# Attention outputs and row maxima sent through DRAM instead of TensorE transposes, in a fused FFN, attention, FFN kernel

## The chip, the cores and the metric

The kernel runs on one core of a Trainium2 chip, as one program. The metric is the device time of one execution in microseconds. The engines are TensorE (PE), VectorE (DVE), ScalarE (ACT), GpSimd (POOL) and SyncE (SP, which here only issues DMAs).

## What is computed

The input `x` is (4, 1024, 128) in float32: 4 batches of 1024 rows. Three residual blocks follow each other, cut here to what matters:

```python
x = x + 0.5 * ffn(layernorm(x))        # silu(x Wg) * (x Wu), then Wd; hidden width 384
x = x + attn(layernorm(x))             # 16 heads of width 8
x = x + 0.5 * ffn(layernorm(x))

qkv = einsum('bne,fe->bnf', x, qkv_w) + qkv_b        # q, k, v: (4, 1024, 16, 8)
scores = einsum('bnhd,bmhd->bhnm', q, k) / sqrt(8)
out = einsum('bhnm,bmhd->bnhd', softmax(scores), v).reshape(b, n, 128)
attn = einsum('bne,fe->bnf', out, out_w) + out_b
```

All data is float32; the products of the scores run on float32 split into an upper and a lower half.

## The kernel before

The 4096 rows are 32 tiles of 128, or 8 blocks of 512. **First stage:** for each block the first FFN, the second layer norm and the projections to q, k and v. The halves of q and k are stored to DRAM (`store_q`, `store_k`, `store_rows`) and read back stacked, 4 heads at a time, into `q_stack` and `k_stack` (`load_stacks`). **Attention:** 16 groups (4 heads of one batch), each in two halves of 512 queries. One half is called a unit, u = 0 to 31. A unit has 8 steps (s), one for each 128 keys, and a step has two half-steps. In each half-step PE issues one tile of scores for the row maxima (`scores_a`, L919, two matmuls into one of two pairs of banks, `ps_a`; they are for work 3 steps ahead, so for the next unit from s = 5 on), two tiles of transposed scores (`scores_b`, L937) and half of the product of the probabilities of the step before with v (`pv`, L950). DVE takes the row maxima, one `tensor_reduce` of 1024 columns for each half-step (L622). ACT takes the exponentials from three banks, `ps_b0`, `ps_b1` and `ps_m` (L527). At s = 0 PE does both halves of the last `pv` of the unit before in the first half-step (16 matmuls) and none in the second.

The maxima must be subtracted inside the matmul, so they are rows of `q_stack`. In step M_STEP = 5 PE transposes the 16 columns of `nmax` into `ps_m` (L988), DVE splits them into upper and lower halves (L631, L635), and four DMAs carry them to `q_stack` (`load_max`, L367); `scores_b` of the next unit waits for them at its first step (`m_loaded`). In step O_STEP = 0 ACT copies the outputs of the unit before to `o_sb` (`copy_o`, L514), PE transposes them into `ps_m` (L976, four instructions), and DVE takes 16 reciprocals a row (L644) and multiplies (L648) into `att`. Around both steps `third_blocked` and `plan_scores` keep `ps_m` free of scores, so that only two score banks are left.

**Tail:** in the last 11 steps there are no more maxima to compute. There `att` is transposed once more (L1036), copied (L713), projected (L1044), added to x (L719), and the third layer norm runs. **Last stage:** the second FFN, 8 blocks; its start also holds the last transposes and the last projection. Every engine runs its instructions in the order of the program; SP's DMAs too are issued in that order, and a wait on SP holds all DMAs behind it. `EARLY_MAX` puts twelve tiles of maxima into the first stage, in blocks 5 to 7; the first of them waits for the first stacks (`qk_loaded`).

Of the kernel before, what the change touches and what calls it, by code (L numbers as in the profile page):

```python
# [34 lines left out]
O_STEP = 0  # L35
M_STEP = 5
# [14 lines left out]
PROJ_STEPS = (1, 2, 4, 5, 6, 8, 9)  # L51
EARLY = TILES // 2
STD_STEP, XT_STEP = 5, 6
LAST = 2 * GROUPS - 1
WARM_UP = 24
# [10 lines left out]
EARLY_MAX = {(n, place): 4 * (n - 5) + place for n in (5, 6, 7) for place in range(4)}  # L66
# [12 lines left out]
V_ORDER += [(2, NBLK - 1), (3, 0), (3, 1)]  # L79
# [17 lines left out]
def third_blocked(u, s, k):  # L97


    i = GH * s + k  # L100
    if u == LAST and s >= XT_STEP - 1:
        return True
    return (u > 0 and GH * O_STEP + 2 <= i < GH * O_STEP + 7) or (u < LAST and GH * M_STEP - 1 <= i < GH * M_STEP + 4)


def plan_scores():

    plan, free, used, opened = {}, {}, [0, 0, 0], None  # L110
    for u in range(2 * GROUPS):
        for s in range(STEPS):
            for k in range(GH):
                i = GH * s + k
                if u > 0 and i == GH * O_STEP + 4:
                    free["outputs", u], opened = used[2], "outputs"
                if u < LAST and i == GH * M_STEP + 2:
                    free["maxima", u], opened = used[2], "maxima"
                banks = [0, 1] if third_blocked(u, s, k) else [0, 1, 2]
                bank = min(banks, key=lambda b: used[b])  # L120
                plan[u, s, k] = bank, used[bank], opened if bank == 2 else None
                if bank == 2:
                    opened = None
                used[bank] = GH * STEPS * u + i + 1
    return plan, free
# [13 lines left out]
def macaron(nc, x_in, wqkv_t, qk_b, v_b, wo_t, out_b, wg_t, wu_t, wd_t, out):  # L139
    with ExitStack() as ctx:  # L140
# [6 lines left out]
        def sem(name):  # L147
# [3 lines left out]
        q_scr = nc.dram_tensor("q_halves_scratch", [BATCH, HALVES, P // PAIRS, 2, PAIRS * UQ], F32).ap()  # L151
        k_scr = nc.dram_tensor("k_halves_scratch", [BATCH, HALVES + 1, P, SEQ], F32).ap()
# [33 lines left out]
        m_rows = sb("m_rows", [GH * BT, 2, HALVES, P], F32R)  # L186
        o_sb = sb("o_sb", [P, UQ], F32)
        o_inv = sb("o_inv", [P, BT, GH], F32)

        att = (parts[:].rearrange("p t i n r -> p (t i n r)").bitcast(F32)[:, 0:TILES * DIM]  # L190
               .rearrange("p (t d) -> p t d", d=DIM))
        consts = xn2[0:3, 0].rearrange("p t d -> p (t d)"), xn2[0:3, 1].rearrange("p t d -> p (t d)")
        attT = wi[:].rearrange("p w h -> p (w h)").bitcast(F32)[:, 0:2 * BLK].rearrange("p (n r) -> p n r", n=2)
# [20 lines left out]
        def attT_bank(n):  # L214
            return ps_a[1][:, n % 2, :] if n < NBLK - 1 else ps_m[:, :]

        def proj_bank(n):
            return ps_a[0][:, n % 2, :] if n < NBLK - 1 else ps_o[:, :]

        m_psum = ps_m[0:GH * BT, 0:P]  # L220
        o_psum = ps_m[:, :].rearrange("p (q h c) -> p q h c", q=BT, h=GH)


# [41 lines left out]
        m_transposed = sem("m_transposed")  # L265
        m_upper_done = sem("m_upper_done")
        m_rows_ready = sem("m_rows_ready")
        m_loaded = [[sem(f"m_loaded{half}_{j}") for j in range(2)] for half in range(2)]
# [4 lines left out]
        o_transposed = sem("o_transposed")  # L273
        inv_done = sem("inv_done")
        rows_written = sem("rows_written")

        bias_added = sem("bias_added")
        attT_done = sem("attT_done")
        attT_copied = sem("attT_copied")
# [5 lines left out]

        scores, third_free = plan_scores()

        @block.sync
        def _(sp):
# [70 lines left out]
            def load_max(v):  # L360
                g, half = v // 2, v % 2
                sp.wait_ge(m_rows_ready, v + 1)
                for j in (1, 0):
                    for i in range(HALVES):
                        row = TILE_ROWS * j + A_ROWS + i
                        dst = q_stack[row:row + 1, g % NBUF, half, :, :].bitcast(F32)
                        sp.dma_start(dst.rearrange("o a (t q) -> o (a t) q", t=BT),  # L367
                                     m_rows[PAIRS * BT * j:PAIRS * BT * (j + 1), half, i, :].bitcast(F32))\
                            .then_inc(m_loaded[half][j], 16)
# [4 lines left out]
            load_stacks(0)  # L374
            store_rows(1, GROUP_ROWS, P, stored)
# [6 lines left out]
            for g in range(GROUPS):  # L382
                load_max(2 * g + 1)
                if g + 2 < GROUPS:
                    if g > 0:
                        sp.wait_ge(s_ready, GH * STEPS * 2 * g)
                    load_stacks(g + 2)
                if g < GROUPS - 1:
                    load_max(2 * g + 2)

# [11 lines left out]
        def _(pool):  # L402
# [54 lines left out]

            rstd_of(3, 0, 0, EARLY)
            rstd_of(3, 1, EARLY, TILES)

        @block.scalar
        def _(act):

            def copy_xT(stage, n):
                i = T_INDEX[stage, n]
                act.wait_ge(xT_done, i + 1)
                act.copy((xT2 if stage == 2 else xT)[:, n % 2, :], ps_m[:, :]).then_inc(xT_copied, 1)  # L467
# [42 lines left out]
            def copy_o(u):  # L510
                act.wait_ge(pv_done, STEPS * (u + 1))
                if past(u):
                    act.wait_ge(o_transposed, u)
# [41 lines left out]
        def _(dve):  # L555
# [142 lines left out]
            for i in range(len(EARLY_MAX) + 1, LEAD_TILES):  # L698
                lead_max(i)
                if i == 14:  # L700
                    split_lower(NBLK - 2)
# [443 lines left out]
```

## Time and profile before

| | us |
|---|---|
| median of 3 runs | 872.35 (872.27 to 872.63) |
| the profiled execution | 872.26 |
| its span in the profile | 870.5 |

| engine | busy us | share of the span |
|---|---|---|
| PE | 856.8 | 98% |
| DVE | 746.9 | 86% |
| ACT | 635.0 | 73% |
| POOL | 66.8 | 8% |

Times in the rows are microseconds from the start of the span unless marked ns. A busy time of PE is modelled from the issue of its matmuls, so the distance between the starts of two matmuls says more than their durations. DVE and ACT instructions overlap a little with the next one (some 0.1 us), so here too the distance of starts is the price.

### The profile page before, as it was taken

The numbers are of one execution on the slowest core, as the hardware profiler recorded it, in microseconds if no ns is written. First come the engines' busy times: TensorE is split into PE (matmuls) and PEld (weight loads), VectorE is DVE, ScalarE is ACT, GpSimd is POOL, SyncE is SP. The second block draws the span as 40 slices with busy tenths as digits, with TensorE's granted clock in tenths as the row PEclk, the third lists the DMA queues.
The fourth block names the chain that finished last, engine by engine and source line by source line (L and its number), as shares of the span: only waits on it lengthen the run. The fifth ranks groups of instructions, "written<-read, shape, count | busy, mean of one in ns | idle before, by whom it ended". The sixth has DMA issues, their size and how long they took to land.

```text
span 870.5 us, 17873 instructions
## 1 busy us (share of the span) xinstructions
PE 856.8 (98%) x7228; PEld 380.7 (44%) x7228; DVE 746.9 (86%) x977; ACT 635.0 (73%) x1157; POOL 66.8 (8%) x116
## 2 busy tenths in 40 slices
PE   8989999999999999999999999999999999999998
PEld 6646553333333333333333333333333333355665
DVE  4766789999999999999999999999999999945543
ACT  2342338888888888888888888888888888866231
POOL 4763310000000000000000000000000000001100
PEclk9999999999999999999999999999999999999999
DMA  5133242110202020202020101102020200000011
GB/s 149 65 94 145 71 178 63 23 42 11 49 3 50 2 50 2 51 2 51 2 51 11 41 24 28 33 20 47 6 50 2 51 2 2 3 3 1 25 37 37
DMA packets 17389, 34.34 MB, mean 39 GB/s; under 512 B 3212, under 2 KB 10380, under 8 KB 15260
## 3 DMA queue, kind: packets, MB, share of 16 engines
q1 hardware_dynamic: 17308, 33.21, 14.3%
q8 instruction: 57, 0.93, 0.5%
q14 instruction: 24, 0.20, 0.1%
HBM read 19.79 MB, written 12.58 MB: 37 GB/s over the span
## 4 chain that ended last, share of the span: by engine, by line
PE 93%; DVE 2%; DMA 1%; POOL 1%; ACT 1%; SPq 1%; issue 1%; DVEq 0%; POOLq 0%
PE ps_a L919 37%; PE ps_o L950 32%; PE ps_o L823 4%; PE ps_b L937 3%; PE ps_a L810 3%; PE ps_a L814 3%; PE ps_m L976 2%; PE ps_b L814 1%; PE ps_b L810 1%; PE ps_b L840 1%; PE ps_m L806 1%; PE ps_a L1044 1%; ACT o_sb L514 1%; DMA k_stack<-k_halves_scratch 1%; PE ps_m L988 1%; POOL xn L424 1%
## 5 line engine op out<-in xcount | busy, mean ns | idle before, releaser
L622 DVE TENSOR_REDUCE nmax<-ps_a 128x1 f32<-128x1024 f32 x512 | 610.6, 1218 | 25.0 <-PE ps_a L919 24.7
L527 ACT ACTIVATE probs<-ps_b 128x512 f32<-128x512 f32 x769 | 430.7, 595 | 75.5 <-PE ps_b L937 44.3
L919 PE MATMUL ps_a<-k_stack,q_stack 33*128 33x512 f32 x1024 | 371.7, 444 | 3.7 <-DMA k_stack<-k_halves_scratch 3.6
L937 PE MATMUL ps_b<-q_stack,k_stack 35*128 35x512 f32 x769 | 312.8, 455 | 0.6 <-ACT probs L527 0.2
L950 PE MATMUL ps_o<-probs,v_all 128*9 128x256 f32 x4096 | 311.1, 381 | 0.0
L919 PEld LDWEIGHTS ps_a<-k_stack,q_stack 33*128 33x128 f32 x1024 | 150.2, 184 | 216.7 <-DVE nmax L622 136.0
L527 ACT ACTIVATE probs<-ps_m 128x512 f32<-128x512 f32 x255 | 151.6, 595 | 18.6 <-PE ps_m L937 3.9
L937 PEld LDWEIGHTS ps_b<-q_stack,k_stack 35*128 35x128 f32 x769 | 130.8, 184 | 16.7 <-ACT probs L527 11.4
L950 PEld LDWEIGHTS ps_o<-probs,v_all 128*9 128x9 f32 x4096 | 64.1, 88 | 160.2 <-issue 82.3
L937 PE MATMUL ps_m<-q_stack,k_stack 35*128 35x512 f32 x255 | 112.8, 442 | 0.0
L415 POOL TENSOR_SCALAR ln_b<-ln_a 128x4 f32<-128x4 f32 (+1 forms) x18 | 4.2, 234 | 740.8 <-DVE ln_a L573 740.8
L473 ACT ACTIVATE silu<-ps_a 128x512 f32<-128x512 f32 x31 | 18.5, 597 | 49.4 <-PE ps_a L810 48.4
L467 ACT COPY xT<-ps_m 128x512 f32<-128x512 f32 x24 | 14.1, 586 | 55.3 <-PE ps_m L806 55.3
L937 PEld LDWEIGHTS ps_m<-q_stack,k_stack 35*128 35x128 f32 x255 | 47.0, 184 | 1.4 <-issue 0.9
L823 PEld LDWEIGHTS ps_o<-w_down,hid 128*128 128x128 f32 x360 | 43.7, 197 | 6.8 <-issue 6.4
L823 PE MATMUL ps_o<-w_down,hid 128*128 128x128 f32 x360 | 44.6, 282 | 0.0
L598 DVE TENSOR_TENSOR hid<-ps_a,silu 128x512 f32<-128x512 f32 x31 | 21.4, 690 | 24.3 <-PE ps_a L814 19.4
L810 PE MATMUL ps_a<-xT,w_gate 128*128 128x512 f32 x62 | 32.3, 602 | 1.6 <-DVE hid L598 0.9
L814 PE MATMUL ps_a<-xT,w_up 128*128 128x512 f32 x62 | 31.7, 592 | 0.0
L603 DVE SCALAR_TENSOR_TENSOR x<-ps_o,x 128x512 f32<-128x512 f32 x15 | 10.4, 691 | 23.9 <-PE ps_o L823 23.9
L424 POOL TENSOR_SCALAR xn<-x,mean,rstd 128x128 f32<-128x128 f32 x62 | 27.1, 454 | 1.7 <-POOL rstd L417 0.2
L590 DVE BATCH_NORM_STATS2 stats<-x 128x6 f32<-128x128 f32 x96 | 20.9, 280 | 4.5 <-DMA x<-x_in 4.0
(74 smaller groups left out, 420.2 us busy)
## 6 DMA issues: line engine op xcount, KB each, us to landing
q_stack<-q_halves_scratch SPq DMA_DIRECT2D x64, 128.0 KB
k_stack<-k_halves_scratch SPq DMA_DIRECT2D x64, 128.0 KB
k_halves_scratch<-parts SPq DMA_DIRECT2D x9, 512.0 KB, 4.4
q_halves_scratch<-parts SPq DMA_DIRECT2D x14, 256.0 KB, 2.5
q_stack<-m_rows SPq DMA_DIRECT2D x128, 4.0 KB
out<-x SPq DMA_DIRECT2D x7, 256.0 KB, 2.3
k_halves_scratch<-parts SPq DMA_DIRECT2D x3, 256.0 KB, 3.1
k_halves_scratch<-parts SPq DMA_DIRECT2D x3, 192.0 KB, 5.2
```

Source lines behind the costliest of these rows:

```text
L424: ins = pool.tensor_scalar(dst[:, n % 2, j, :], x[:, t, :], mean[:, t:t + 1], rstd[:, t:t + 1], ALU.add, ALU.mult)
L473: act.activation(silu[:, c, :], bank, ACT.Silu).then_inc(silu_done, 1)
L527: act.activation(probs[:, s % 2, h, :], score_banks[scores[u, s, k][0]][:, :], ACT.Exp, scale=SCALE_QK).then_inc(exp_done, 1)
L590: ins = dve.bn_stats(stats[:, bass.ds(t, 1), :].rearrange("p o s -> p (o s)"), x[:, bass.ds(t, 1), :].rearrange("p o d -> p (o d)"))
L598: dve.tensor_tensor(hid[:, par, c, :], bank, silu[:, c, :], ALU.mult).then_inc(hid_done, 1)
L622: dve.tensor_reduce(nmax[:, half, j, a, t:t + 1], (bank or ps_a[j])[:, :, :], AX.XY, ALU.max, negate=True).then_inc(max_done, 1)
L810: pe.matmul(banks[0], w_gate[:, c * P:(c + 1) * P], xT[:, n % 2, :], start=True, stop=True).then_inc(gate_done, 1)
L814: pe.matmul(banks[1], w_up[:, c * P:(c + 1) * P], xT[:, n % 2, :], start=True, stop=True).then_inc(up_done, 1)
L823: mm = pe.matmul(ps_o[:, j * P:(j + 1) * P], hid[:, n % 2, c, j * P:(j + 1) * P], w_down[:, c, :], start=(c == 0), stop=(c == CH - 1))
L919: mm = pe.matmul((bank or ps_a[j])[:, kh, :], q_stack[rows, c, half, a, q0:q0 + P], k_stack[rows, c, a, kh * 512:(kh + 1) * 512], start=Tr ...
L937: pe.matmul(score_banks[bank][:, :], k_stack[rows, c, a, s * P:(s + 1) * P], q_stack[rows, c, half, a, :], start=True, stop=True).then_inc ...
L950: mm = pe.matmul(ps_o[VW * h:VW * h + DH + 1, cols], v_all[:, g // BG * KT + s, g % BG * GH + h, :], probs[:, s % 2, h, cols], start=(s == ...
```

## The change

It replaces every transpose of outputs and maxima on PE.

- Outputs: `o_sb` is stored to DRAM (`store_o`, 32 stores of 256 KB). Once a batch's four groups are stored, two DMAs gather a block of 512 rows, already with the channels on partitions, and a second tensor with each head's sum spread over its 8 channels (`gather_o`). DVE inverts the 128x512 sums (`invert_sums`, one `reciprocal` for each of 8 blocks, in step 4 of a unit after the split of the maxima, or in the last stage), POOL multiplies and adds the bias (`normalize`), and the result is the operand of the projection. `transpose_o`, `transpose_att`, `write_rows` and `copy_attT` are gone.
- Maxima: DVE splits `nmax` in SBUF (16 columns), transposes the 32 columns in blocks of 32x32, and the result goes to DRAM in one DMA and to `q_stack` in two more. This is now done at the end of step 4.
- The third score bank is never blocked: `plan_score` rotates the three banks.
- The projections come at other steps, the third layer norm in three ranges instead of two, the first two transposes of its rows go to `ps_a1`.
- In block 5 of the first stage the first tile of early maxima comes behind `down` instead of ahead of it, and SP waits for the first stacks before it stores further rows.
- The last `down` runs chunk by chunk, so that only a third of it waits for the last chunk. The warm-up is 22 matmuls instead of 24.

```diff
-PROJ_STEPS = (1, 2, 4, 5, 6, 8, 9)
+INVERT_STEP = 4
+PROJ_STEPS = (0, 1, 2, 3, 4, 5, 8)
+def plan_score(u, s, k):
+    i = GH * (STEPS * u + s) + k
+    return i % 3, i - 2
             def load_max(v):
                 sp.wait_ge(m_rows_ready, v + 1)
+                rows = m_scr[half].rearrange("r x b c -> b (r x) c")
+                sp.dma_start(rows, m_rows[:, half, :]).then_inc(m_stored, 16)
+                sp.wait_ge(m_stored, 16 * (v + 1))
                 for j in (1, 0):
...
+                    sp.dma_start(dst.rearrange("i a q -> i (a q)").bitcast(F32),
+                                 m_scr[half, HALVES * j:HALVES * (j + 1)].rearrange("r x b c -> r (x b c)"))\
+                        .then_inc(m_loaded[half][j], 16)
+            def store_o(u):
+                sp.wait_ge(o_copied, u + 1)
+                sp.dma_start(o_scr[2 * (g // BG) + half, g % BG], o_sb[:, :]).then_inc(o_stored, 16)
+                if g % BG == BG - 1:
+                    gather_o(2 * (g // BG) + half, u)
+            def gather_o(n, u):
+                sp.wait_ge(o_stored, 16 * (u + 1))
+                if n >= 2:
+                    sp.wait_ge(o_divided, n - 1)
+                rows = o_scr[n].rearrange("g (h w) q -> (g h) w q", w=VW)
+                sp.dma_start(gathered[:, n % 2, 0, :], rows[:, 0:DH, :]).then_inc(o_gathered[n % 2], 16)
+                sp.dma_start(gathered[:, n % 2, 1, :], rows[:, DH:DH + 1, :].broadcast_to((HEADS, DH, BLK)))\
+                    .then_inc(o_gathered[n % 2], 16)
             load_stacks(0)
+            sp.wait_ge(qk_loaded[0], 16 * LOADS)
             store_rows(1, GROUP_ROWS, P, stored)
...
+            def normalize(n):            # on POOL
+                pool.wait_ge(sums_inverted, n + 1)
+                pool.tensor_tensor(attT[:, n, :], gathered[:, n % 2, 0, :], gathered[:, n % 2, 1, :],
+                                   ALU.mult).then_inc(o_divided, 1)
+                pool.wait_ge(o_divided, n + 1)
+                pool.tensor_scalar(attT[:, n, :], attT[:, n, :], b_v[:, 0:1], None, ALU.add).then_inc(att_ready, 1)
...
+            def split_max(v, half):      # on DVE
+                dve.wait_ge(max_done, GH * BT * (v + 1))
+                raw = nmax[:, half].rearrange("p j a t -> p j (a t)")
+                dve.tensor_copy(m_split[half][:, :, 0, :], raw).then_inc(m_upper_done, 1)
                 dve.wait_ge(m_upper_done, v + 1)
+                dve.tensor_tensor(m_split[half][:, :, 1, :], raw, m_split[half][:, :, 0, :].bitcast(F32),
+                                  ALU.subtract).then_inc(m_lower_done, 1)
+                dve.wait_ge(m_lower_done, v + 1)
+                dve.transpose(m_rows[:, half, :], m_halves[:, half, :].bitcast(F32)).then_inc(m_rows_ready, 1)
+            def invert_sums(n):
+                dve.wait_ge(o_gathered[n % 2], 16 * 2 * (n // 2 + 1))
+                sums = gathered[:, n % 2, 1, :]
+                dve.reciprocal(sums, sums).then_inc(sums_inverted, 1)
...
                         if ahead:
                             maxima(v, v_half, (s + LEAD) % STEPS, 1)
+                        if s == STEPS - LEAD - 1 and not (last and half == 1):
+                            split_max(u + 1, 1 - half)
+                        if s == INVERT_STEP and u > 0 and (u - 1) // 2 % BG == BG - 1:
+                            invert_sums(2 * ((u - 1) // 2 // BG) + 1 - half)
...
             for n in range(NBLK):        # the last stage, on DVE
                 for c in range(CH):
                     gated(NBLK + n, n % 2, c, up_bank[c])
+                    if c == 1 and n == 1:
+                        invert_sums(NBLK - 1)
...
                 hidden(n, n, 0, pairs[gate_pair(n, 0)])
-                early_max(n, 0)
+                if n != FIRST_EARLY:
+                    early_max(n, 0)
                 if n >= 1:
...
                     down(n - 1, n - 1)
+                if n == FIRST_EARLY:
+                    early_max(n, 0)
...
                 second_hidden(n, 2)
+                if n == 1:
+                    project(NBLK - 1)
```

## Rows read from the trace of the kernel before

**Rows 1.** The page's busy times and shares of the engines.

```profile
PE 856.8 (98%) x7228; PEld 380.7 (44%) x7228; DVE 746.9 (86%) x977; ACT 635.0 (73%) x1157; POOL 66.8 (8%) x116
```

**Rows 2.** Chain that ended last, in order of time: start us, us, what; first and last period.

```profile
148.88 1.03 PE ps_o L950 x16
...
746.78 0.98 PE ps_o L950 x16
```

**Rows 3.** Timeline of PE around step 0: start, us, engine, line, op, out<-in, shapes, count.

```profile
397.21 0.50 PE L919 MATMUL ps_a<-k_stack,q_stack 33*128 33x512 f32 x1
...
397.99 0.66 PE L976 MATMUL ps_m<-ident,o_sb 128*128 128x128 f32 x4
398.57 0.49 PE L919 MATMUL ps_a<-k_stack,q_stack 33*128 33x512 f32 x1
...
399.94 0.49 PE L919 MATMUL ps_a<-k_stack,q_stack 33*128 33x512 f32 x1
```

**Rows 4.** Timeline of PE around step 5 of the same unit.

```profile
407.21 0.49 PE L919 MATMUL ps_a<-k_stack,q_stack 33*128 33x512 f32 x1
...
409.32 0.28 PE L988 MATMUL ps_m<-ident,nmax 128*16 128x128 f32 x1
...
411.31 0.50 PE L919 MATMUL ps_a<-k_stack,q_stack 33*128 33x512 f32 x1
```

**Rows 5.** Timeline of ACT around step 0.

```profile
397.34 0.59 ACT L514 COPY o_sb<-ps_o 128x512 f32<-128x512 f32 x1 [0.15 <-PE ps_o L950]
397.83 1.09 ACT L527 ACTIVATE probs<-ps_b 128x512 f32<-128x512 f32 x2
```

**Rows 6.** DVE's maxima: two back to back in the timeline, and their group.

```profile
399.61 2.35 DVE L622 TENSOR_REDUCE nmax<-ps_a 128x1 f32<-128x1024 f32 x2
```

```profile
L622 DVE TENSOR_REDUCE nmax<-ps_a 128x1 f32<-128x1024 f32 x512 | 610.6, 1218 | 25.0 <-PE ps_a L919 24.7
```

**Rows 7.** DVE's groups by shape: busy us, mean ns | idle before.

```profile
L648 DVE TENSOR_TENSOR parts<-ps_m,o_inv 128x128 f32<-128x128 f32 x32 | 9.3, 291 | 1.1
...
L631 DVE CAST m_rows<-ps_m 16x128 fp32r<-16x128 f32 x32 | 8.6, 269 | 1.4 <-PE ps_m L988 1.4
L644 DVE RECIPROCAL o_inv<-ps_m 128x16 f32<-128x16 f32 x32 | 7.9, 248 | 3.3 <-PE ps_m L976 3.3
...
L569 DVE TENSOR_TENSOR ln_d<-stats 128x16 f32<-128x16 f32 x2 | 0.4, 180 | 0.0
```

**Rows 8.** DMAs: issue of four rows of maxima; small transfers, KB, us to landing.

```profile
411.25 2.68 SPq L367 DMA_DIRECT2D q_stack<-m_rows  x4
```

```profile
q_halves_scratch<-parts SPq DMA_DIRECT2D x2, 64.0 KB, 2.1
...
b_v<-v_b SPq DMA_DIRECT2D x1, 0.5 KB, 3.1
```

**Rows 9.** Block 5 of the first stage: PE's timeline; a window: us, PE busy, granted clock, DMA share, GB/s.

```profile
65.40 0.73 PE L919 MATMUL ps_a<-k_stack,q_stack 33*128 33x512 f32 x2 [3.64 <-DMA k_stack<-k_halves_scratch]
66.06 4.54 PE L823 MATMUL ps_o<-w_down,hid 128*128 128x128 f32 x24
70.40 0.68 PE L806 MATMUL ps_m<-ident,xn 128*128 128x128 f32 x4
```

```profile
68.00:69.00 1.00, 1.00 (x7) 0.50 0.32 117
```

**Rows 10.** Tail and end: the chain, PE's timeline, POOL's groups.

```profile
767.35 1.09 PE ps_a L1044 x8
...
807.88 2.68 PE ps_o L823 x24
...
810.56 0.86 PE ps_a L810 x2
...
864.46 1.60 PE ps_o L834 x12
```

```profile
798.98 1.13 PE L810 MATMUL ps_a<-xT,w_gate 128*128 128x512 f32 x2
```

```profile
L424 POOL TENSOR_SCALAR xn<-x,mean,rstd 128x128 f32<-128x128 f32 x62 | 27.1, 454 | 1.7 <-POOL rstd L417 0.2
...
L443 POOL TENSOR_TENSOR x<-x,b_out 128x512 f32<-128x512 f32 x8 | 10.1, 1268 | 0.7
```

More of the change, by code:

```diff
@@ L64 @@
 FILL = 384
-EARLY_MAX = {(n, place): 4 * (n - 5) + place for n in (5, 6, 7) for place in range(4)}
+FIRST_EARLY = 5
+EARLY_MAX = {(n, place): 4 * (n - FIRST_EARLY) + place for n in range(FIRST_EARLY, NBLK) for place in range(4)}
 LEAD_TILES = 2 * (STEPS + LEAD)
@@ L94, in step_order @@
     return LONE_ORDER if u == LAST or u == LAST - 1 and s >= STEPS - LEAD else ORDER
[L97 to L125, printed above, removed]
+def plan_score(u, s, k):
+    i = GH * (STEPS * u + s) + k
+    return i % 3, i - 2
 def past(count):
@@ L466, in copy_xT @@
                 act.wait_ge(xT_done, i + 1)
[L467 removed]
+                act.copy((xT2 if stage == 2 else xT)[:, n % 2, :], xT_bank(stage, n)).then_inc(xT_copied, 1)
             def silu_chunk(f, c, bank):
@@ L536, in _ @@
             copy_o(2 * GROUPS - 1)
-            def first_step():
-                silu_chunk(NBLK, 0, gate_bank[0])
-                silu_chunk(NBLK, 1, gate_bank[1])
-                act.wait_ge(attT_done, NBLK)
-                act.wait_ge(proj_done, NBLK - 2)
-                act.activation(attT[:, 1, :], ps_m[:, :], ACT.Identity, bias=b_v[:, 0:1]).then_inc(attT_copied, 1)
-                silu_chunk(NBLK, 2, gate_bank[2])
-            first_step()
-            for n in range(1, NBLK):
+            for n in range(NBLK):
                 for c in range(CH):
-                    if c == CH - 1 and n < NBLK - 1:
+                    if c == CH - 1 and 1 <= n < NBLK - 1:
                         copy_xT(3, n + 1)
@@ L827, in down_last @@
             def down_last():
[L829 removed]
+                pe.wait_ge(hid_done, 2 * CH * NBLK - 1)
                 pe.wait_ge(res_done, 2 * NBLK - 1)
[L831 to L836 removed]
+                for c in range(CH):
+                    if c == CH - 1:
+                        pe.wait_ge(hid_done, 2 * CH * NBLK)
+                    for j in range(BT):
+                        mm = pe.matmul((ps_o, ps_m)[j // 2][:, j * P:(j + 1) * P],
+                                       hid[:, (NBLK - 1) % 2, c, j * P:(j + 1) * P], w_down[:, c, :],
+                                       start=(c == 0 and j % 2 == 0), stop=(c == CH - 1 and j % 2 == 1))
+                        if c == CH - 1 and j % 2 == 1:
+                            mm.then_inc(down_done, 1)
             def project_qk(n):
@@ L903, in _ @@
             pe.wait_ge(consts_set, 1)
-            with pe.Fori(0, WARM_UP // 4):
-                for j in range(4):
+            with pe.Fori(0, WARM_UP // 2):
+                for j in range(2):
                     pe.matmul(ps_o[:, 0:P], ident[:, :], ident[:, :], start=True, stop=True)
@@ L925, in scores_b @@
             def scores_b(u, c, half, s, k):
-                bank, free, behind = scores[u, s, k]
+                bank, free = plan_score(u, s, k)
                 if free > 0:
                     pe.wait_ge(exp_done, free)
-                if behind == "outputs":
-                    pe.wait_ge(rows_written, u)
-                if behind == "maxima":
-                    pe.wait_ge(m_rows_ready, u + 2)
                 j, a = step_order(u, s)[k] // 2, step_order(u, s)[k] % 2
                 if s == 0 and a == 0:
-                    pe.wait_ge(m_loaded[half][j], 16 * HALVES * (u // 2 + 1))
+                    pe.wait_ge(m_loaded[half][j], 16 * (u // 2 + 1))
                 rows = head_rows(j, ALL_ROWS)
```

224 lines of the change are left out of this document (80 added, 144 removed).

## The prediction, made before the changed kernel ran

> **What bounds the kernel now.** I read the busy times first: PE is busy 98% of the span, DVE 86% [rows 1]. A share says nothing of the local order, so next the chain that ended last: it returns to the same 16 matmuls of step 0 every period, 29 times between the two rows, which makes a unit (746.78 - 148.88) / 29 = 20.62 us [rows 2]. Then one unit in the timeline. From 399.94 to 407.21 lie six undisturbed half-steps: 1.212 us each [rows 3, 4]. 16 of them would be 19.39; the other 1.23 us lie in two places. Step 0: its first half-step starts 1.64 us ahead of 397.21 (4 scores and 16 pv), the second takes 1.36 and the third 1.37, so 4.37 in all [rows 3]. Step 5: from 407.21 to 411.31 three half-steps take 4.10 instead of 3.64, so 0.46 too much [rows 4]. Is DVE hidden behind PE? Two reduces take 2.35 and one 1.22, so back to back they start 1.13 apart [rows 6], under PE's 1.212. DVE thus has only 0.08 us to spare in a half-step. A reduce starts 0.79 after its half-step (400.73 against 399.94) and ends 2.01 after it; its bank is needed 2.42 after it. With 0.05 for a semaphore, 0.36 us of delay on DVE are free, and what goes beyond stalls PE.
>
> **Step 0 without transposes.** With T = 0 at the start of the unit, the second half-step starts at 1.64 and is now 0.67 long (two pairs of scores), so the third could start at 2.31. ACT is late next: its copy of the outputs starts at 397.34, 1.77 in unit time, and the two exponentials behind it 0.49 and 0.98 later, the last ending at 3.35 [rows 5]. The pv of the third half-step needs that one: it starts at 3.40 and takes 0.55, so the fourth half-step starts at 3.95 instead of 4.37. Gain 0.42 a unit. DVE's limit there, 1.64 + 0.79 + 1.22 + 0.05 = 3.70, is earlier. Ends: 0.15 (if ACT's delay grows) and 0.68 (if it goes).
>
> **Step 5 without the transpose and with three banks** gains the 0.46. In its place DVE splits and turns in step 4. Price: a small operation of 16 columns is 0.18 [rows 7]; the first waits for the last reduce to end, each of the others for the one before it (0.04). The reduce of the tenth half-step ends at 3.95 + 6 x 1.212 + 2.01 = 13.23, the three operations at 13.9, and the next reduce starts at 13.8 instead of 13.23. No row shows the block transpose of 32 columns; the 16 columns (0.18) and the 128 (0.29) [rows 7] bound it, and I take 0.2 as nearest in size. Of the delay of 0.57, 0.36 are free: PE stalls 0.21 (ends 0 and 0.5). Net gain of an ordinary unit: 0.42 + 0.46 - 0.21 = 0.67, times 29: **-19.5**. Unit 0 has no outputs before it: **-0.25**.
>
> **The maxima's way.** m_rows is ready at 13.9, and the unit ends at 19.9. SP starts at once (411.25 is 0.03 behind DVE) and needs 0.67 for each DMA [rows 8]. The store, then a wait, then the loads: nothing is behind that wait but the stack loads, due a unit later, and the output's store. Small transfers took 2.1 to 3.1 from issue to landing [rows 8], so both land at 13.95 + 2 x 2.1 = 18.2 or at worst 20.2; the second head pair is issued 0.67 later and needed 0.67 later. I take it as hidden, since the 3.1 was taken among the loads of the start; the worst end costs 0.3 a unit, 9 us. The store of outputs and the gathers fall into the first 12 us of a unit and are hidden behind the exponentials.
>
> **The reciprocal is the largest unknown.** Eight on 128x512, six of them in units with maxima (7, 8, 15, 16, 23, 24), right behind the split. The trace has one of 16 columns: 248 ns. Other operations on PSUM of 128 columns take 291 and 269; at 1.04 ns a column (one a cycle of 0.96 GHz; a reduce of 1024 columns takes 1218) their fixed parts are 158 and 135 [rows 6, 7]. So the reciprocal spends 90 to 113 ns on 16 columns, 5.6 to 7.1 ns each, and 512 of them 3.0 to 3.75 us. I take **3.3**. One column a cycle would be 0.69. All of it comes on top, since the split has used up what was free: the next reduce starts at 13.8 + 3.3 - 0.1. 6 x 3.2 = **+19.2**.
> The Trainium skill, page VectorE: DVE Perf Modes, section on the walkthrough of the pipeline, calls this an iterative divide with a repeat count of 8. By 8 cycles a column it would be an estimated 4.4 us; the 248 ns of 16 columns speak against it, since only 115 ns would be left fixed.
>
> **First stage.** PE waits 3.64 us for the first stacks, and the `down` behind the wait then takes 4.54 at a granted clock of 0.50, 1.2 GHz [rows 9]. With `down` first, PE goes on at 61.76, is through at about 64.4 with full clock, issues the tile (0.66) and reaches the transposes at 65.0 if the stacks are there, at 66.1 if they land at 65.4 as before. 70.40 - 65.0 = **-5.4**, at least -4.3; SP's new wait takes the competing stores away, which makes the first likelier. The wait delays only stores that are due much later. The removed transpose of the first maxima: -0.2. The shorter warm-up: 0, since POOL's norms set that start.
>
> **Tail.** From step 0 of unit 30 to the last stage: 798.98 - 746.12 = 52.9 (746.12 is the row of the pv less 0.66) [rows 2, 10]. Without maxima a step takes 4 x 0.49 = 1.96 on ACT and about as much on PE, a projection 1.09 more [rows 5, 10]. Unit 30: 12.4 for five steps, 3 x 3.05 for the rest = 21.6. Unit 31: eight steps 15.7, four projections 4.4, two transposes of rows 1.1, the last pv 1.0 = 22.1. Its seventh projection waits: DVE is through with the addition before at 10.8, inverts until 14.1, POOL multiplies 1.27 and adds the bias, 1.1 by 128 columns at 454 ns scaled [rows 10], so 16.6 against 15.0: +1.6. 52.9 - 45.3 = **-7.6**.
>
> **Last stage.** Two groups of four transposes leave: **-0.9**. A chunk of the hidden layer is 4 x 0.43 = 1.72, a `down` 2.68 [rows 10]: six chunks, one `down` and four transposes (0.4) put the eighth projection, which now stands behind the third chunk of block 1, 13.4 us into the stage. Its reciprocal stands behind the second product of that block on DVE, which is through 0.7 behind its chunk, at 12.0 (13.4 less a chunk and the transposes, and 0.7), so 12.0 + 3.3 + 0.1 + 1.3 + 1.1 = 17.8: PE waits **+4.4**. A gap of 3.64 brought the clock to half for a while [rows 9], which cost 4.34 - 2.68 = 1.7 [rows 9, 10], so **+1.7** more. The last `down` waits with a third of its matmuls: **-1.1** of the 3 us behind 864.46 [rows 10].
>
> **Sum:** -19.5 - 0.25 + 19.2 - 5.4 - 0.2 - 7.6 - 0.9 + 4.4 + 1.7 - 1.1 = -9.7. The span goes from 870.5 to 860.8; the profiled execution lies 1.8 above its span, at 872.26, 0.1 under the median. Forecast: **862.6**.
>
> **Rivals.**
> (B) The reciprocal runs at one column a cycle (0.69 us): the six cost 3.5 in all, the waits of the seventh projection go, the eighth waits 1.8 with no loss of clock. -19.5 - 0.25 + 3.5 - 5.4 - 0.2 - 9.2 - 0.9 + 1.8 - 1.1 = -31: 841. Against it: the 248 ns, 75 to 95 more than such an operation would take.
> (C) Slower: each reciprocal in a unit keeps PE idle for its length and 0.1 us. If that passes the 3.64 us after which the clock fell [rows 9], each stall also costs 1.7. At 3.75 us: 8 places (the six, the seventh and eighth projection) x 0.45 = 3.6, and 6 x 1.7 = 10.2: +4 us, 876; at 4.4 us 882. It decides from a reciprocal of about 3.5 us. For it: the upper end of my bound reaches it. Against it: only one such fall is in the trace.
> By the Trainium skill, page TensorE: Matmul & The Clock Gate, an idle engine is throttled to half rate until it is busy again; one gap of this trace agrees.
> (D) The clock falls in the six gaps of 3.4 us too: 6 x 1.7 on the forecast, 872.8, no change. One gap of 3.64 lost it, so this is open; I don't count it, since the new gaps are a little shorter than that one.
> (E) The maxima land late, 3.1 us a transfer plus a wait on SP behind the gathers: 0.3 to 1 us in 31 units, 872 to 893.
> (F) The transposes' time comes back as other waits on DVE (split 0.5 instead of 0.21, step 0 gains 0.15): 29 x 0.56 = 16, 879. Nothing in the rows asks for it.
>
> **Chances.** Forecast 0.52 (own range 854 to 870), B 0.12, C 0.12, D 0.12, E 0.07, F 0.05. The measurement tells 0.2%, 1.7 us, from no change. Faster: the forecast, B, and a part of D: 0.68. Same: most of D, some of E: 0.11. Slower: C, F, most of E: 0.21. The range leaves out B's and C's far ends: 846 to 876.
>
> **What would show it.** An ordinary unit at 19.95 us, and step 0 at 3.95 with PE released by ACT; one reciprocal at 3.3 us and PE idle as long right behind it, six times; a granted clock of 1.00 there; the loads of the maxima landing before the unit ends (no wait of L937 for a DMA); PE going on through 61 to 66 us at full clock; a wait of some 4 us ahead of the eighth projection. The prediction is wrong if the reciprocal lies outside 3.0 to 3.75, if DVE's split stalls PE by more than 0.5, or if a DMA becomes what scores wait for.

## The result: 984.39 us, 13% slower, and the profile after

The kernel after takes 984.39 us (median of 980.65, 981.47, 987.32 and 1132.73) against 872.37 before, in the same session. The ratio, without the run of 1132.73, is 1.127, with a 95% interval of 1.122 to 1.132. The forecast was 862.6 in a range of 846 to 876, with 0.21 for slower: wrong in sign, and far outside the range. The profiled execution took 980.65.

The page of the kernel after: busy times, then from the 40 slices the granted clock of TensorE in tenths.

```profile
PE 944.5 (96%) x7032; PEld 380.6 (39%) x7032; DVE 759.5 (78%) x952; ACT 631.7 (65%) x1156; POOL 90.2 (9%) x134
...
PEclk9999999999975799999755999985555555998899
```

PE has 196 matmuls fewer than in [rows 1] and is busy 87.7 us longer. It can't be more work, so a matmul takes longer on the mean. The clock line says why: 13 of the 40 slices stand at 0.7 or less. The same line of the kernel before has none:

```profile
PEclk9999999999999999999999999999999999999999
```

**The ordinary unit came out as forecast.** The chain in order of time (start us, us, what) for three units, at full clock:

```profile
224.34 0.98 PE ps_o L942 x16
...
244.22 0.98 PE ps_o L942 x16
...
264.12 0.98 PE ps_o L942 x16
```

The period is 19.89 us, 0.73 less than in [rows 2] (forecast: 0.67 less). The new operations on DVE, by group (busy us, mean ns | idle before):

```profile
L714 DVE RECIPROCAL gathered<-gathered 128x512 f32<-128x512 f32 x8 | 26.6, 3327 | 0.0
...
L644 DVE STREAM_TRANSPOSE m_rows<-m_halves 128x32 f32<-128x32 f32 x32 | 6.8, 212 | 1.1
```

The reciprocal takes 3.33 us (taken: 3.3), the block transpose 0.21 (taken: 0.2).

**What a reciprocal does to PE.** Unit 7, the first with one. DVE's timeline, then PE's (start, us, what, [idle before <- releaser]):

```profile
277.06 0.21 DVE L644 STREAM_TRANSPOSE m_rows<-m_halves 128x32 f32<-128x32 f32 x1
277.27 3.35 DVE L714 RECIPROCAL gathered<-gathered 128x512 f32<-128x512 f32 x1
280.54 2.29 DVE L628 TENSOR_REDUCE nmax<-ps_a 128x1 f32<-128x1024 f32 x2
```

```profile
277.38 0.39 PE L915 MATMUL ps_a<-k_stack,q_stack 33*128 33x512 f32 x1
...
277.70 0.62 PE L942 MATMUL ps_o<-probs,v_all 128*9 128x256 f32 x8
281.76 0.79 PE L915 MATMUL ps_a<-k_stack,q_stack 33*128 33x512 f32 x1 [3.44 <-DVE nmax L628]
...
282.91 1.04 PE L942 MATMUL ps_o<-probs,v_all 128*9 128x256 f32 x8
283.88 0.79 PE L915 MATMUL ps_a<-k_stack,q_stack 33*128 33x512 f32 x1
```

PE is idle for 3.44 us, about as forecast. But it comes back at half speed. The eight matmuls of a pv take 1.04 instead of 0.62, and the half-steps follow each other 2.12 apart (281.76, 283.88) instead of 1.21. The loads of the maxima are issued at 279.30, long before the unit ends, and no score waits for them.

**And it stays there.** Windows of 10 us (PE busy, granted clock, DMA share, GB/s), then the step 0 of each unit in the chain:

```profile
270.00:280.00 10.00, 8.32 (x84) 1.00 0.27 75
280.00:290.00 10.00, 8.24 (x48) 0.52 0.01 2
...
300.00:310.00 10.00, 10.00 (x60) 0.50 0.01 2
...
320.00:330.00 10.00, 9.92 (x64) 0.59 0.30 71
330.00:340.00 10.00, 10.00 (x104) 1.00 0.04 15
```

```profile
662.32 1.82 PE ps_o L942 x16
697.19 1.82 PE ps_o L942 x16
730.90 1.82 PE ps_o L942 x16
764.61 1.82 PE ps_o L942 x16
798.33 1.82 PE ps_o L942 x16
832.04 1.61 PE ps_o L942 x16
```

A unit at half clock (1.2 GHz) takes 33.71 us (the four from 697.19 to 832.04), so each us spent there costs (33.71 - 19.89) / 33.71 = 0.41 us. In windows of 10 us, twice what the clock lacks of 1.00, times 10, gives the time at half clock. In the attention there are four stretches: 48 us from 280 on (the second reciprocal lies in it), 10 from 464 on, 44 from 492 on, and 181 from 652 on. The last one starts at the fifth reciprocal and runs on through five whole units, of which only the first holds another. Together that is 283 us, and 283 x 0.41 = 116 us. The time is 118 us over the forecast.

All four stretches end at the same place, the 16 matmuls of step 0 where two pv stand back to back. The last row shows it: 1.61 instead of 1.82, the end of the group already fast. But most such groups don't end it; those at 662.32 to 798.33 were as dense.

The run of 1132.73 us had a mean clock of 0.701, against 0.848 in the profiled one. It has no trace, but the same reckoning fits it: 2 x (1 - 0.701) x 1130.9 = 676 us at half clock, times 0.41, is 277; without them 855. The same sum for the profiled run gives 2 x 0.152 x 978.9 = 298 us, 122, and 859.

**First stage, tail and end.** PE's timeline in block 5, which answers to [rows 9], then at the waits for POOL and at the start of the last stage, which answer to [rows 10]:

```profile
62.25 2.84 PE L813 MATMUL ps_o<-w_down,hid 128*128 128x128 f32 x24
66.02 0.73 PE L915 MATMUL ps_a<-k_stack,q_stack 33*128 33x512 f32 x2 [0.93 <-DMA k_stack<-k_halves_scratch]
66.68 0.66 PE L796 MATMUL ps_m<-ident,xn 128*128 128x128 f32 x4
...
891.74 2.08 PE L1005 MATMUL ps_a<-w_out,parts 128*128 128x128 f32 x8 [1.73 <-POOL parts L466]
...
901.97 1.12 PE L800 MATMUL ps_a<-xT,w_gate 128*128 128x512 f32 x2
...
920.73 2.07 PE L1005 MATMUL ps_m<-w_out,parts 128*128 128x128 f32 x8 [5.08 <-POOL parts L466]
```

`down` ran at full clock, and the transposes came at 66.68 instead of 70.40: 3.7 us. Both waits for POOL end in a projection at half clock, 2.08 and 2.07 instead of 1.05 to 1.16.

### The profile page after: what moved, and what is told of

It is laid out like the page before. It is cut to its first block, busy times and chain, and to the rows that moved or that the text cites. A ratio compares the mean times of both kernels' runs of the same rounds, so it can differ in the third digit from the quotient of the medians.

```text
span 978.9 us, 17371 instructions
## 1 busy us (share of the span) xinstructions
PE 944.5 (96%) x7032; PEld 380.6 (39%) x7032; DVE 759.5 (78%) x952; ACT 631.7 (65%) x1156; POOL 90.2 (9%) x134
## 4 chain that ended last, share of the span: by engine, by line
PE 59%; DVE 32%; SPq 2%; issue 2%; DMA 2%; POOL 2%; ACT 0%; POOLq 0%; DVEq 0%
DVE nmax L628 29%; PE ps_a L915 24%; PE ps_o L942 20%; PE ps_o L813 3%; PE ps_a L800 2%; PE ps_a L804 2%; DVE gathered L714 1%; DMA q_stack<-xn 1%; PE ps_b L800 1%; PE ps_b L804 1%; PE ps_b L833 1%; PE ps_a L1005 1%; PE ps_b L929 1%; PE ps_m L796 1%; DMA k_stack<-k_halves_scratch 1%
## 5 line engine op out<-in xcount | busy, mean ns | idle before, releaser
L542 ACT ACTIVATE probs<-ps_b 128x512 f32<-128x512 f32 x683 | 387.8, 596 | 127.7 <-PE ps_b L929 101.6
L915 PE MATMUL ps_a<-k_stack,q_stack 33*128 33x512 f32 x1024 | 427.1, 508 | 18.7 <-DVE nmax L628 15.7
L942 PE MATMUL ps_o<-probs,v_all 128*9 128x256 f32 x4096 | 368.8, 444 | 0.0
L929 PE MATMUL ps_b<-q_stack,k_stack 35*128 35x512 f32 x683 | 320.3, 514 | 1.2
L915 PEld LDWEIGHTS ps_a<-k_stack,q_stack 33*128 33x128 f32 x1024 | 179.4, 216 | 283.1 <-DVE nmax L628 173.0
L542 ACT ACTIVATE probs<-ps_m 128x512 f32<-128x512 f32 x341 | 203.3, 596 | 67.3 <-PE ps_m L929 49.3
L929 PE MATMUL ps_m<-q_stack,k_stack 35*128 35x512 f32 x341 | 175.7, 515 | 0.6
L929 PEld LDWEIGHTS ps_m<-q_stack,k_stack 35*128 35x128 f32 x341 | 73.9, 217 | 7.0 <-ACT probs L542 4.5
L463 POOL TENSOR_TENSOR parts<-gathered 128x512 f32<-128x512 f32 x8 | 10.3, 1283 | 580.8 <-DVE gathered L714 580.8
L529 ACT COPY o_sb<-ps_o 128x512 f32<-128x512 f32 x32 | 18.8, 587 | 16.0 <-PE ps_o L942 16.0
```

Of the source, the lines that this page charges most:

```text
L529: act.copy(o_sb[:, :], ps_o[:, :]).then_inc(o_copied, 1)
L542: act.activation(probs[:, s % 2, h, :], score_banks[plan_score(u, s, k)[0]][:, :], ACT.Exp, scale=SCALE_QK).then_inc(exp_done, 1)
L915: mm = pe.matmul((bank or ps_a[j])[:, kh, :], q_stack[rows, c, half, a, q0:q0 + P], k_stack[rows, c, a, kh * 512:(kh + 1) * 512], start=Tr ...
L929: pe.matmul(score_banks[bank][:, :], k_stack[rows, c, a, s * P:(s + 1) * P], q_stack[rows, c, half, a, :], start=True, stop=True).then_inc ...
L942: mm = pe.matmul(ps_o[VW * h:VW * h + DH + 1, cols], v_all[:, g // BG * KT + s, g % BG * GH + h, :], probs[:, s % 2, h, cols], start=(s == ...
```

## The experiments

The theory: the reciprocal's length on DVE makes the gap, the gap takes PE's clock, and what follows in the attention doesn't bring it back; the rest of the change is sound and worth what the forecast gave it. The rivals: that the loss comes from the trips through DRAM (their issues on SP, their contention with the stack loads); that the time lies in the gaps' own length; that the clock falls for another reason than PE's idleness. All ratios are to the kernel before on the same chip (873.4, 873.2 and 872.9 us).

### One column inverted instead of 512

```diff
             def invert_sums(n):
...
-                sums = gathered[:, n % 2, 1, :]
+                sums = gathered[:, n % 2, 1, 0:1] if n < NBLK - 2 else gathered[:, n % 2, 1, :]
```

> The changed kernel with one change: the six reciprocals inside units with maxima invert one column instead of 512 (the other columns stay as gathered, so six blocks of the output are not divided rightly). Everything else, DMAs and waits included, is as changed. My theory: the loss is TensorE's clock, which falls in the 3.4 us gaps behind these reciprocals and then stays at half for tens of us. Then nothing falls in the units: 29 periods of 19.89, granted clock 1.00 up to the tail, 850 us (144.7 for the first row of pv, 29 x 19.89, 126.4 of tail, 1.8). Rival, the DMA traffic or the three-bank rotation lets the clock fall: clock still near 0.85 and about 960. Rival, the DVE time alone: 980 less 6 x 3.2 = 961.

This kernel leaves out most of the divisions of six blocks, so it shows a time and is no usable kernel. Measured: 849.57 us in one execution and 885.67 in the other, which is the profiled one; its mean clock was 0.946, the other's 0.992. So without the six long reciprocals the DRAM trips cost nothing that keeps the time from 850. But the profiled one lost its clock once, in unit 23, though no long operation was left there. DVE and PE in its timeline:

```profile
597.35 0.16 DVE L714 RECIPROCAL gathered<-gathered 128x1 f32<-128x1 f32 x1 [1.21 <-DMA gathered<-outputs_scratch]
597.43 2.35 DVE L628 TENSOR_REDUCE nmax<-ps_a 128x1 f32<-128x1024 f32 x2
...
598.71 0.79 PE L915 MATMUL ps_a<-k_stack,q_stack 33*128 33x512 f32 x1 [1.52 <-DVE nmax L628]
...
675.79 1.64 PE L942 MATMUL ps_o<-probs,v_all 128*9 128x256 f32 x16
```

DVE waits 1.21 us for a gather (the forecast had called the gathers hidden). The gather was issued at 592.00, once an output store issued behind eight stack loads had landed, 6.7 us after its issue. PE waits 1.52, and the clock is at half from there to the 16 matmuls at 675.79: 77 us, 32 us of time. That explains most of the 36 between the two. Not every short wait does it: in unit 7 of the same trace PE waits 0.62 us, and the clock stays at 1.00. The run left the question how short a gap can be.

### The gap filled with matmuls

Four matmuls of 512 columns whose result is overwritten stand in the gap, ahead of step 6, in the six units. DVE's work is as in the change.

```diff
                         z = tail_step(last, half, s)
+                        if s == 6 and 0 < u < LAST and (u - 1) // 2 % BG == BG - 1:
+                            bank, free = plan_score(u, s, 0)
+                            pe.wait_ge(exp_done, free)
+                            for _ in range(4):
+                                pe.matmul(score_banks[bank][:, :], ident[:, :], xT[:, 0, :], start=True, stop=True)
```

> The changed kernel with all reciprocals, and four 128x512 matmuls on PE (into the score bank that is next, overwritten by the scores) ahead of step 6 of the six units, where PE otherwise waits 3.4 us. If idleness in the gap is what brings the clock down: clock 1.00 in the units, only the 6 x 3.2 us of DVE left, 850 + 19 = 869 us. If the clock falls for another reason (the reciprocal itself, its power, the traffic): about 980 as before.

Measured: 870.44 us median of eight (867.0 the profiled one), ratio 0.9965, interval 0.9953 to 0.9978. Two of the eight took 882.37 and 882.65 at a mean clock of 0.979, the other six (from which the ratio is taken) 867.0 to 871.62 at 0.992 to 0.998. So a stretch at half clock can still come now and then; neither of the two has a trace that would show where. Nothing was taken away, work was added, and the kernel is 114 us faster than the changed one. PE's timeline:

```profile
278.18 3.70 PE L1032 MATMUL ps_m<-xT,ident 128*128 128x512 f32 x8
281.82 0.50 PE L915 MATMUL ps_a<-k_stack,q_stack 33*128 33x512 f32 x1
```

The score behind the fill starts at 281.82, as late as in the changed kernel (281.76), but it takes 0.50 and not 0.79. So the lateness itself costs its 3.3 us and no more; the idleness costs the clock.

### The same matmuls behind the gap

As above with `s == 7`: the gap stays, and the dense work comes two half-steps later.

> As the last, but the four 128x512 matmuls come behind the gap, ahead of step 7. They take 3.4 us at full clock and 6.9 at half, and the gap stays. If the clock stays low because the attention's own mix of matmuls doesn't bring it back while dense ones do: it falls six times and is back within or just behind the four matmuls, 850 + 19 + 6 x (5 to 7 for the matmuls, 2 for the half-steps at half clock) = 911 to 923. If it stays low for a time of its own whatever runs: near 980 plus 20 to 40, 1000 to 1020.

Measured: 912.70 and 912.88 us, ratio 1.046, interval 1.043 to 1.049. Windows of 5 us at the first gap, and the group of added matmuls (some of its records are missing):

```profile
280.00:285.00 5.00, 3.65 (x20) 0.50 0.01 2
285.00:290.00 5.00, 5.00 (x13) 0.50 0.00 0
290.00:295.00 5.00, 5.00 (x42) 0.99 0.00 0
```

```profile
285.59 4.64 PE L1032 MATMUL ps_b<-xT,ident 128*128 128x512 f32 x5
```

The clock is at 0.50 until the matmuls have run, and back as they end, after each of the six gaps. The two executions agree within 0.2 us, but two are too few to say that the scatter is gone: the two of the next experiment agree within 0.5 without any such matmuls. Against the filled gap a fall costs (912.8 - 870.4) / 6 = 7.1 us, its cure included, in place of 29 (116 over four stretches).

### The kernel before, with a reciprocal

The other way round: nothing of the change, but one unused reciprocal of 128x512 at step 5 of the same six units.

```diff
+                        if ahead and s == M_STEP and u > 0 and (u - 1) // 2 % BG == BG - 1:
+                            dve.reciprocal(junk[:, :], silu[:, 0, :])
                         if ahead:
                             maxima(v, v_half, (s + LEAD) % STEPS, 1)
```

> The kernel before, with one more instruction in the same six units (7, 8, 15, 16, 23, 24): a 128x512 reciprocal of data that nobody uses, behind the split of the maxima. If the gap alone does it, whatever else was changed: PE idle some 3.2 us six times, the clock falls and stays low for tens of us, 872 + 19 + 30 to 110 = 920 to 1000. If the old kernel's transposes keep or restore the clock: 891 to 902.

Measured: 1060.93 us, ratio 1.216, interval 1.212 to 1.219, above what was expected. PE's wait, the next half-step, and the clock line:

```profile
293.61 0.49 PE L922 MATMUL ps_a<-k_stack,q_stack 33*128 33x512 f32 x1 [3.00 <-DVE nmax L623]
...
295.22 0.79 PE L922 MATMUL ps_a<-k_stack,q_stack 33*128 33x512 f32 x1
```

```profile
PEclk9989999999955555559965556999875556999999
```

The first score behind the gap still takes 0.49, the next one 0.79: the granted clock falls at 294.4, some 0.8 us after PE has gone on. All four gaps of 3.0 us that met the full clock lost it. So a gap of 3.0 us is enough, in a kernel without a single new DMA, and 16 of 40 slices of 26.5 us stand near half. So the loss belongs neither to the DRAM trips nor to the new order of the matmuls, and the transposes that the change removed would not have saved the clock.

### The sums inverted before they are spread

The changed kernel inverts each sum as often as a head has rows. Here a block's sums are gathered once each as 128 x 64, inverted at step 6 (at step 3 in unit 31), stored, and read back spread. It costs one more store and load a block. The core of it:

```diff
             def gather_o(n, u):
...
+                sp.dma_start(sums[:, n % 2, :], rows[:, DH, :].rearrange("h (c x) -> h c x", c=DH))\
+                    .then_inc(sums_gathered, 16)
                 sp.dma_start(gathered[:, n % 2, 0, :], rows[:, 0:DH, :]).then_inc(o_gathered[n % 2], 16)
-                sp.dma_start(gathered[:, n % 2, 1, :], rows[:, DH:DH + 1, :].broadcast_to((HEADS, DH, BLK)))\
+
+            def spread(n):
+                sp.wait_ge(sums_inverted, n + 1)
+                sp.dma_start(inv_scr[n].rearrange("h (c x) -> h c x", c=DH), sums[:, n % 2, :]).then_inc(inv_stored, 16)
+                sp.wait_ge(inv_stored, 16 * (n + 1))
+                sp.dma_start(gathered[:, n % 2, 1, :], inv_scr[n].unsqueeze(1).broadcast_to((HEADS, DH, BLK)))\
                     .then_inc(o_gathered[n % 2], 16)
...
             def invert_sums(n):
-                dve.wait_ge(o_gathered[n % 2], 16 * 2 * (n // 2 + 1))
-                sums = gathered[:, n % 2, 1, :]
-                dve.reciprocal(sums, sums).then_inc(sums_inverted, 1)
+                dve.wait_ge(sums_gathered, 16 * (n + 1))
+                dve.reciprocal(sums[:, n % 2, :], sums[:, n % 2, :]).then_inc(sums_inverted, 1)
```

> The changed kernel with each reciprocal done before the sums are spread: the sums of a block are gathered as 128 x 64, inverted once each (by the reciprocal of 3327 ns for 512 columns some 0.45 us), stored, and read back spread over the head's rows; the six of the attention are issued at step 6, the seventh at step 3 of its unit. Nothing of the result is left out. Theory (the reciprocal's width makes the gap, the gap makes the clock fall, everything else of the change is sound): no PE wait over 0.5 us in any unit, the granted clock 1.0 throughout the attention, and the time at or below the 849.6 of the run with one-column reciprocals, since the tail's two long ones go too: 845, between 840 and 850. It also takes the sums' gather out of DVE's way, whose landing cost that run 1.2 us of wait in one unit. Rival (the loss is in the DRAM trips or in their contention with the stack loads, and the one-column run was a lucky one): 865 or more, as one more store and load per block are added.

Measured: 847.10 us, ratio 0.9706, interval 0.9693 to 0.9718. Its clock line and the reciprocal's group:

```profile
PEclk9999999999999999999999999999999999999899
```

```profile
L729 DVE RECIPROCAL sums<-sums 128x64 f32<-128x64 f32 x8 | 4.4, 544 | 0.0
```

With 0.54 us for a reciprocal the clock holds through the attention, and the change is worth 26 us. Whether the sums are inverted before or after they are spread is nearly the whole difference between 3% faster and 13% slower.

### The same, with the first stage as before

SP's wait for the first stacks is taken out, and `early_max(5, 0)` stands ahead of `down` and of the residual again.

> The same kernel with the first stage's part of the change undone: SP doesn't wait for the first stacks before it stores the second half of block 1's rows, and block 5's first lead maximum stands ahead of down again on PE and ahead of the residual on DVE. The traces of before and after have block 5's fourth phase at 70.40 and 66.68, so this should cost 3.7 us against the kernel with it: 849 if that one gives 845 (a ratio of 1.0044). If the gain were taken back later (the attention's start limited by the last projections instead), the two would be within 0.5 us.

Measured: 853.55 us, 6.45 more than with it, where 3.7 was expected. PE's timeline without and with the reordering:

```profile
65.39 1.22 PE L923 MATMUL ps_a<-k_stack,q_stack 33*128 33x512 f32 x2 [3.26 <-DMA k_stack<-k_halves_scratch]
66.54 5.44 PE L824 MATMUL ps_o<-w_down,hid 128*128 128x128 f32 x24
71.82 0.60 PE L807 MATMUL ps_m<-ident,xn 128*128 128x128 f32 x4
```

```profile
61.44 2.84 PE L828 MATMUL ps_o<-w_down,hid 128*128 128x128 f32 x24
65.19 0.73 PE L930 MATMUL ps_a<-k_stack,q_stack 33*128 33x512 f32 x2 [0.91 <-DMA k_stack<-k_halves_scratch]
65.85 0.66 PE L811 MATMUL ps_m<-ident,xn 128*128 128x128 f32 x4
```

The transposes are 5.97 us apart, and the rest of the 6.45 isn't placed. The fall behind a wait of 3.26 us took the whole `down` this time (5.44 us, against 4.54 in [rows 9] and 2.84 at full clock): what a fall costs varies even in the same place.

### One gap, long and short

Into the kernel with compact sums comes one unused reciprocal, at step 4 of unit 12, with all 512 columns in the first kernel and 256 in the second.

```diff
                             split_max(u + 1, 1 - half)
+                        if u == 12 and s == INVERT_STEP:
+                            dve.reciprocal(junk[:, 0:512], silu[:, 0, 0:512])
```

> The compact kernel with one unused 128 x 512 reciprocal at step 4 of unit 12, a place where nothing of the change happens. As the prediction priced it: 3.3 us, or 5.0 with a clock fall, each time. Theory now (a fall lasts until a denser stretch ends it, and the attention has none that ends it surely): 3.3 us and a stretch at half clock of any length between 13 and 180 us, each us of it costing 0.41 (a unit takes 33.7 in place of 19.9): between 8 and 75 us, a mean near 30, and not the same from run to run.

> The same with half the columns, 1.66 us of DVE: PE's gap is about 1.5 us. In the run with one-column reciprocals a wait of 1.52 us came just before a fall of 80 us. Theory (a gap of 1.5 us can be enough): at least some of the runs show a stretch at half clock and a loss of 8 us or more, others 1.5. Rival (that fall had another cause, a DMA contention or the reload, and a gap must be near 3 us): 1.5 us in every run and a clock of 1.0.

Measured, eight executions each, in order of size:

| | us |
|---|---|
| 512 columns | 855.73, 856.84, 856.91, 857.07, 910.08, 939.27, 952.84, 953.18 |
| 256 columns | 850.61, 854.78, 854.94, 882.58, 883.87, 886.88, 894.47, 950.79 |

Here the scatter is the result, so every execution counts. PE's first score behind the gap, long and short:

```profile
381.09 0.79 PE L933 MATMUL ps_a<-k_stack,q_stack 33*128 33x512 f32 x1 [3.31 <-DVE nmax L645]
```

```profile
379.63 0.79 PE L933 MATMUL ps_a<-k_stack,q_stack 33*128 33x512 f32 x1 [1.72 <-DVE nmax L645]
```

The long gap lost the clock in all eight, going by the times and the mean clocks (0.990 or less, against 0.996 to 0.998 without it): the least is 8.6 over 847.1, so 3.3 for the gap and 5.3 for (by 0.41) 13 us at half clock, about as long as the shortest stretch of the changed kernel (10). The most is 106 over, some 250 us at half clock from one stall of 3.3. The short gap of 1.72 us lost it in seven of eight by the same signs; one execution, 850.61, shows a mean clock of 0.996, the same as the kernel without it. The price of a gap here is thus not a number but a distribution: 9 to 106 us for 3.3 us of idleness, 3.5 (with no fall to be seen) to 104 for 1.7. The rival for the short gap falls.

### The eighth projection one block later

The compact kernel still waits 5.2 us for POOL ahead of the eighth projection, and then runs at half clock. PE gets one block of the last stage in front of it.

```diff
                 second_hidden(n, 2)
-                if n == 1:
+                if n == 2:
                     project(NBLK - 1)
```

The waits and DVE's part (`add_projected`, its sums and variance) move by one block with it.

> The compact kernel with the eighth projection one block of the last stage later on PE (behind block 2's last hidden pair) and its addition and sums one block later on DVE. In the compact kernel's trace PE waits 5.2 us for POOL at this projection, and then runs it and the next pair at half clock (2.08, 1.91 and 1.69 us for three groups that take 1.02 each at full clock, 2.6 us more). One block of this stage is 8.2 us of PE work, more than the wait. Theory: wait and fall both go, 7.8 us: 839.3, between 837 and 842. Rival (DVE, busy alongside in this stage, or the rsqrt on POOL that now comes a block later, becomes the bound; or the waits add up elsewhere): half of it or nothing, 843 to 847.

Measured: 839.98 us, ratio 0.9621, interval 0.9607 to 0.9635. The projection, first in the compact kernel and then here:

```profile
786.94 2.08 PE L1020 MATMUL ps_m<-w_out,parts 128*128 128x128 f32 x8 [5.21 <-POOL parts L482]
```

```profile
790.75 1.05 PE L1020 MATMUL ps_m<-w_out,parts 128*128 128x128 f32 x8
```

The wait and its clock fall are gone, 7.1 us of the 7.8 expected. This is the fastest version measured: 33 us, or 3.8%, below the kernel before.

## Why the prediction was wrong

Against the profiled execution of before (872.26), term by term:

| step | forecast | after |
|---|---|---|
| 29 ordinary units | -19.5 | 29 x (20.62 - 19.89) = -21.2 |
| six gaps behind the reciprocal, their own length | +19.2 | +15.7 |
| clock in the attention | 0 | 283 us at half, +116 |
| first stage | -5.4 | -3.7 |
| tail, from unit 30 on | -7.6 | -2.8 (50.1 us) |
| last stage and end | +4.1 | 76.9 against 71.5: +5.4 |

With the two small terms (-0.45) the right column gives +109; measured +108.4.

- **The step that failed is the price of a clock fall, and leaving it out of the forecast.** The text had all the parts: a reciprocal of 3.3 us, PE idle as long six times, and a gap in the trace after which the clock stood at 0.50. It named the case as rival D, gave it 0.12 and 1.7 us a fall, and reasoned that the new gaps are shorter than the one of 3.64. Both halves were wrong. A gap of 3.0 us in the kernel before, and one of 1.7 or 1.5 in the compact kernel and with one column, lost the clock. And the 1.7 us were read at a `down` of 24 matmuls that follow each other without a pause, which brought the clock back within its own length. The attention did not do that: its matmuls of 33 and 35 rows with 512 columns, and of 9 columns, kept the engine busy for 10.00 of 10 us in the records, and yet the clock stayed at 0.50 for up to 181 us. Four added matmuls of 128 rows and 512 columns had it back by their end (4.64 us), six times out of six. Which property of the matmuls decides it, no run separates. The four stretches cost 29 us each, 17 times the price taken.
- Rivals C and D had the right mechanism. But their times, 876 to 882 and 872.8, carry the same price of 1.7 us, so that no case in the text came near the result. The highest time in it, E's worst end of 893, is for another reason: the maxima did not land late.
- The Trainium skill, page "TensorE: Matmul & The Clock Gate", section "HAM oscillation — how this bites in real kernels", tells of a kernel whose waits between groups of matmuls drop TensorE to half rate group after group. The traces agree for the long waits: PE waited 3.0 to 4.7 us for DVE at full clock 15 times (four in the changed kernel, six with the matmuls behind the gap, four in the kernel before with a reciprocal, one with one long gap), and the clock fell every time. By the same page's section "What's actually happening" a busy engine comes back to full rate; the four matmuls behind the gap did so, the attention, 10.00 us busy of 10 in the records, did not for up to 181 us. Here the measurement decides: the records' busy share doesn't tell whether the clock will come back.
- **Ordinary unit:** right, and slightly better than forecast (19.89 against 19.95). Step 0, the split, the reciprocal's length and the maxima's trip came as worked out; in the unit that starts at 243.49 the fourth half-step starts at 247.45, 3.96 after it (forecast 3.95).
- **Six gaps:** four of 3.3 to 3.4 us, as forecast; in the two that fall into a stretch at half clock PE waits only 1.09, since DVE then has time to spare: 15.7 in all.
- **First stage:** the order of events was right, the size short by 1.7: the stacks landed at 66.0 rather than by 65.0. In the compact kernel they landed at 65.2.
- **Tail:** too good by 4.8. A step with a projection takes 3.25 and not 3.05 (866.44 to 869.69 in PE's timeline of unit 30). By the compact kernel, whose tail takes 46.8 us, 3.3 of it come with a longer wait for the seventh projection (1.73 against 0.98) and the half clock behind it; the forecast had a wait there and no fall.
- **Last stage:** the wait of 5.1 against 4.4, and its fall some 2.6 against 1.7 (by the compact kernel: three groups of 2.08, 1.91 and 1.69 in place of 1.02 each). POOL's multiplication took 1.27, but its addition of the bias 1.61, not the 1.1 scaled up from 128 columns.
- **Gathers:** called hidden, and in the changed kernel's trace they were: the reciprocals' group has 0.0 us of idle time before it. But one held DVE for 1.21 us in the run with one column, and one for 1.29 in the run with the matmuls behind the gap, where it made PE's wait 4.73 us.

## What to carry to other kernels

An operation that stands between the engine that sets the pace and its next input is not to be priced by its length alone: in this attention a pause of TensorE of 1.7 us cost 3.5 to 104 us. Before a long operation goes onto VectorE's queue, look in the trace at whether the stage behind it brings the clock back, as the 24 matmuls of a `down` did here; if not, shorten the operation (here by inverting before spreading, 3.3 to 0.54 us), or fill the gap with matmuls (114 us gained by adding work). And take the price of a clock fall from the stage in which it will happen, not from another one.

## What the runs showed that was not expected

- The attention of this kernel runs equally steadily at either clock. The same order of instructions took 19.89 us a unit at 1.00 and 33.71 at 0.50, with PE busy for 9.8 to 10.0 of 10 us in both. Where no matmuls were added, a fall behind a wait for DVE ended only in or right behind the 16 back-to-back pv matmuls of a step 0, in all eleven stretches of the traces (four in the changed kernel, four in the kernel before with a reciprocal, one each with one column, the long gap and the short gap). But only 11 of the 37 such groups that ran at half clock brought it back, and what sets these 11 apart is open.
- The fall isn't tied to the moment at which PE stops or goes on. In unit 7 of the changed kernel it came at 280.3, 1.4 us before PE went on; behind the gap that ended at 493.77 in the run with added matmuls it came at 494.9, 1.2 us after. And a shorter wait may or may not bring it: the same wait of 1.73 us for POOL, ahead of the seventh projection, lost the clock in the changed kernel and kept it at 1.00 in the run with the filled gaps.
- The outcome of one and the same stall scatters: 855.73 to 953.18 us for one kernel on one chip.
- A reciprocal took 3327 ns for 512 columns and 544 for 64, so 6.2 ns a column and some 145 fixed, against 1.19 a column for the reduce, its fixed part included (1218 ns for 1024 columns, [rows 6]).
